# Sharing a chunk's jobs among its 16 steps by weight instead of by fixed counts, in a fused attention and mixture-of-experts kernel

## The chip, the cores and the metric

The kernel runs on one core of one Trainium2 chip. The metric is the device time of one execution in microseconds (us), lower is better. Times shown are of whole executions. The profile is of one execution, recorded by the hardware profiler. PE is TensorE, PEld its weight loads, DVE is VectorE, ACT is ScalarE, POOL is GpSimd and SP is SyncE, which here only issues DMAs.

## The reference, cut to what matters

```python
# attention: B=2, S=2048, E=256, H=16 heads of 16, relative positions clipped at 20
q, k, v = proj(Wq, bq), proj(Wk, bk), proj(Wv, bv)
idx = clip(pos[None, :] - pos[:, None], -20, 20) + 20
attn = softmax((q @ k.T + einsum(q, rel_k[idx])) / sqrt(16))
w = attn @ v + einsum(attn, rel_v[idx])
x = layernorm(x + w @ Wo.T + bo)
# experts: one routing per batch row, top 2 of 8 experts, 256 -> 1024 -> 256, gelu
x = layernorm(x + layernorm(x + sum_k weight_k * expert_k(x)) * gamma + beta)
```

## The kernel before

The program has four parts: small tables, the projections (to 250 us of the profile), the attention (250 to 2185 us) and the experts (to the end). The change touches only the attention.

The attention handles 2 x 4 groups of four heads, one after the other. A group's 2048 queries are four **chunks** of 512, numbered 0 to 3. A chunk has 16 **steps**, one for each tile of 128 keys, in the order that a table `ORDER` gives. In a step PE computes the transposed scores `st_ps` of four heads in two pairs (`second`, two matmuls of 512 columns for a pair; more and smaller ones where the tile meets the diagonal: `near`, L828, and `side`, L837), ACT takes exp of each pair to `pr` (L937), and PE multiplies `pr` of the step before with v (`values`, L856). POOL copies the diagonal band of `pr` to `pw`.

The exponent needs each row's maximum first. So the scores of a later chunk are also computed untransposed, one (head, query tile, key chunk) at a time, only for their maximum. That is the **job stream**, one list for the whole group (`STREAM`), worked through in a fixed order. Its kinds are:
- "m": 128 x 512 scores, one L810 matmul on PE, then DVE's maximum (L1034). Away from the diagonal this is one reduction (**plain**). Near the diagonal it is one or two reductions and a fused add-and-maximum over the window with the relative term (L1039; **windowed**). The windowed jobs come after most plain ones.
- "d": the relative products of two or three query tiles (L749, three short matmuls), copied by ACT (L915) and sent out by ACT with two DMAs; DVE only counts it.
- "r": three small transposes (L773) that turn the finished maxima into rows. They wait for the chain of five small DVE instructions (`split_rows`, L1077 to L1081) behind a chunk's last maximum. DVE copies them (L1043), SP sends them as three DMAs into `qs` (L632, semaphore `max_rows`), and the next chunk's first `second` waits for that.
- "w" and "t": relative values and the final transposes of the group before, in chunk 0 only.

A job uses one of three PSUM banks (`RING`), so PE can be at most three jobs ahead of DVE. PE runs its instructions in program order, and `chunk` interleaves them: in a step one job comes ahead of pair 0, one ahead of pair 1, two ahead of `values`, and the rest of the step's jobs behind it. In step 0 of a chunk all jobs come behind `values`. Which jobs a step gets is decided by `plan`. DVE works through the stream alone, so its own order doesn't depend on `plan`.

`PLAN_B` is chunk 0 (and `PLAN_B0` the first group's), `PLAN_C1` chunk 1, `PLAN_C2` chunk 2 and `PLAN_A` chunk 3, whose jobs belong to the next group. `PLAN_C2_END` is chunk 2 of the last group, whose chunk 3 has no jobs. A loop of seven rounds runs chunks 1, 2, 3 and the next group's chunk 0.

SP loads the next group's q, k and v over the present one's as soon as the present group no longer reads them. Two of these loads, in chunk 3 (`load_first`):

```python
hold(s_st, val(last, NST, 2 * (QT * LQ + NEAR)))   # NEAR = 5: both pairs of chunk 3's step 4 done
load_k(go, 0, 0, CH, s_knear)                      # six DMAs, L616
hold(s_st, val(last, NST, 2 * (QT * LQ + END)))    # END = 9: step 8 done
load_k(go, 1, P * NT, S, s_kend)
```

In `scores`, the first job of the next group that reads keys 0 to 511 (`m0`, key chunk 0, the fifth windowed job of `PLAN_A`) waits for `s_knear`, named `k_near_loaded`.

## Time and profile before

| | us |
|---|---|
| median of 3 executions | 2776.26 (2772.62 to 2783.86) |
| the profiled execution | 2780.79 |
| its span, first to last instruction | 2778.7 |
| busy PE / DVE / ACT / POOL | 2477.2 / 1797.3 / 1319.8 / 486.4 |
| attention, 250 to 2185 us | 1935 |

The span is what the rows below divide. 2.1 us of the profiled execution lie outside it. Busy time of PE is modelled at the end of each matmul: a matmul of 512 columns is shown as 0.38 to 0.39 us long, though the next can start 0.22 us after it began.

### The profile page before, as it was taken

The numbers are of one execution on the slowest core, as the hardware profiler recorded it, in microseconds if no ns is written. First come the engines' busy times: TensorE is split into PE (matmuls) and PEld (weight loads), VectorE is DVE, ScalarE is ACT, GpSimd is POOL, SyncE is SP. The second block draws the span as 40 slices with busy tenths as digits, with TensorE's granted clock in tenths as the row PEclk, the third lists the DMA queues.
The fourth block names the chain that finished last, engine by engine and source line by source line (L and its number), as shares of the span: only waits on it lengthen the run. The fifth ranks groups of instructions, "written<-read, shape, count | busy, mean of one in ns | idle before, by whom it ended". The sixth has DMA issues, their size and how long they took to land. (4 is left out here: it accounts for less than half of the span.)

```text
span 2778.7 us, 55011 instructions
## 1 busy us (share of the span) xinstructions
PE 2477.2 (89%) x17240; PEld 1152.2 (41%) x17240; DVE 1797.3 (65%) x4873; ACT 1319.8 (47%) x1541; POOL 486.4 (18%) x892
## 2 busy tenths in 40 slices
PE   4838999999999999999999999899999669989998
PEld 2412333433433343343334334333433346656666
DVE  3848887877777777777877777887786142432123
ACT  2512655455456545555654555565456422342222
POOL 1550211111122112111211121112122120001000
PEclk8966999999999999999999999999999879999999
DMA  4883223333422342442233234333321240001000
GB/s 159 273 235 88 59 63 79 79 79 85 85 64 66 77 81 52 99 91 68 65 81 78 53 69 106 78 69 76 82 51 44 50 132 16 8 23 61 8 8 16
DMA packets 391606, 212.23 MB, mean 76 GB/s; under 512 B 179319, under 2 KB 380539, under 8 KB 391291
## 3 DMA queue, kind: packets, MB, share of 16 engines
q1 hardware_dynamic: 299930, 167.31, 25.4%
q10 hardware_dynamic: 91360, 41.05, 5.6%
q8 instruction: 157, 2.57, 0.4%
q14 instruction: 159, 1.29, 0.2%
HBM read 124.83 MB, written 83.02 MB: 75 GB/s over the span
## 5 line engine op out<-in xcount | busy, mean ns | idle before, releaser
L1034 DVE TENSOR_REDUCE mx<-sc_ps 128x1 f32<-128x512 f32 (+5 forms) x2368 | 1260.1, 570 | 397.1 <-PE sc_ps L810 380.9
L937 ACT ACTIVATE pr<-st_ps 128x1024 f32<-128x1024 f32 x1024 | 1003.7, 1022 | 801.8 <-PE st_ps L830 453.6
L810 PE MATMUL sc_ps<-ks,qs 96*128 96x512 bf16 (+3 forms) x2432 | 718.8, 361 | 58.7 <-DVE on L1069 17.1
L830 PE MATMUL st_ps<-qs,ks 99*128 99x512 bf16 (+3 forms) x2304 | 621.3, 350 | 26.4 <-issue 18.2
L856 PE MATMUL o_ps<-pr,vs 128*32 128x512 f32 (+4 forms) x5120 | 557.5, 525 | 0.4 <-ACT pr L937 0.4
L986 POOL COPY pw<-pr 32x128 f32<-32x128 f32 (+3 forms) x752 | 230.0, 306 | 1259.4 <-ACT pr L937 1163.9
L810 PEld LDWEIGHTS sc_ps<-ks,qs 96*128 96x128 bf16 x2432 | 195.6, 98 | 571.9 <-DVE mx L1034 222.3
L830 PEld LDWEIGHTS st_ps<-qs,ks 99*128 99x128 bf16 x2304 | 215.4, 100 | 222.3 <-ACT pr L937 69.4
L1423 PE MATMUL hp_ps<-x1t,w1s 128*128 128x512 f32 x512 | 231.0, 604 | 21.6 <-ACT hid L1499 17.5
L1499 ACT ACTIVATE hid<-hp_ps,b1s 128x512 f32<-128x512 f32 x128 | 86.1, 686 | 273.9 <-PE hp_ps L1423 273.7
L1437 PE MATMUL op_ps<-w2s,hid 128*128 128x256 f32 x960 | 212.7, 383 | 0.0
L1620 DVE SCALAR_TENSOR_TENSOR y<-op_ps,wb,y 128x256 f32<-128x256 f32 x60 | 24.9, 477 | 280.0 <-PE op_ps L1437 280.0
L1039 DVE CUSTOM_DVE_ANT_0 near<-sc_ps,near 128x160 f32<-128x160 f32 (+1 forms) x704 | 203.9, 290 | 0.0
L1437 PEld LDWEIGHTS op_ps<-w2s,hid 128*128 128x128 f32 x960 | 184.6, 192 | 32.5 <-issue 7.6
L856 PEld LDWEIGHTS o_ps<-pr,vs 128*32 128x32 f32 x5120 | 110.7, 109 | 183.4 <-issue 122.6
L975 POOL TENSOR_TENSOR near<-near,mneg 128x2048 f32<-128x2048 f32 x32 | 115.4, 3607 | 366.1 <-PE sc_ps L810 245.7
L915 ACT ACTIVATE band_rows<-sc_ps 128x332 f32<-128x332 f32 (+1 forms) x215 | 109.7, 510 | 130.4 <-PE sc_ps L749 116.5
L1423 PEld LDWEIGHTS hp_ps<-x1t,w1s 128*128 128x128 f32 x512 | 96.8, 193 | 142.1 <-issue 108.1
L828 PE MATMUL st_ps<-ident,near 128*128 128x128 f32 x512 | 142.7, 279 | 2.6 <-ACT pr L937 1.8
L749 PE MATMUL sc_ps<-line,qs 96*128 96x166 bf16 x528 | 76.2, 243 | 42.8 <-DMA qs<-q_parts 31.4
L837 PEld LDWEIGHTS st_ps<-ident,side 128*32 128x32 f32 x1920 | 71.6, 110 | 95.9 <-issue 95.9
L837 PE MATMUL st_ps<-ident,side 128*32 128x32 f32 x1920 | 110.8, 201 | 0.0
(148 smaller groups left out, 1363.3 us busy)
## 6 DMA issues: line engine op xcount, KB each, us to landing
near<-skewed_rows SPq DMA_DIRECT2D x32, 1280.0 KB, 7.5
skewed_rows<-band_rows ACTq DMA_DIRECT2D x98, 220.5 KB, 2.8
skewed_rows<-band_rows ACTq DMA_DIRECT2D x117, 147.0 KB, 2.1
k_parts<-parts SPq DMA_DIRECT2D x64, 192.0 KB, 3.4
qs<-q_parts SPq DMA_DIRECT2D x192, 64.0 KB, 2.4
ks<-k_parts SPq DMA_DIRECT2D x144, 64.0 KB, 2.3
ks<-k_parts SPq DMA_DIRECT2D x48, 192.0 KB, 6.6
v_ones<-vst SPq DMA_DIRECT2D x64, 136.0 KB, 2.2
```

Source lines behind the costliest of these rows:

```text
L810: mm = pe.matmul(bank[:, a - lo:e - lo], qs[0:KR, qc, h, q0:q0 + P], ks[0:KR, kind, h, a:e], start=(i == 0), stop=True, skip_group_check=True)
L828: mm = pe.transpose(st[:, h, place:place + P], near[:, qc % 2, row + kt, HP:HP + P], ident[:, :])
L830: mm = pe.matmul(st[:, h, a - CH * qc:e - CH * qc], ks[:, kind, h, P * kt:P * kt + P], qs[:, qc, h, a - CH * qc:e - CH * qc], start=(i == ...
L837: mm = pe.matmul(st[rows:rows + HP, h, place:place + HP], side[:, qc % 2, TPC * h + qt - TPC * qc, :], ident[:, pick:pick + HP], start=Fal ...
L856: mm = pe.matmul(ops[HP * h:HP * h + HP, a - CH * qc:e - CH * qc], vs[:, kind, place:place + HP], pr[:, n % PRB, h, a - CH * qc:e - CH * q ...
L937: act.activation(pr[:, n % PRB, 2 * pair:2 * pair + 2, :], st[:, 2 * pair:2 * pair + 2, :], ACT.Exp).then_inc(s_exp, 1)
L975: pool.tensor_tensor(own, own, mneg[:, :].unsqueeze(2).to_broadcast([P, HG * TPC, P]), ALU.add).then_inc(s_less, 1)
L986: pool.tensor_copy(pw[a:e, :, lo:lo + m], pr[a:e, n % PRB, :, lo - CH * qc:lo - CH * qc + m]).then_inc(s_pw, 1)
L1034: ins = dve.tensor_reduce(mx[:, row, place:place + 1], bank[:, a:e], AX.X, ALU.max)
L1039: ins = dve.tensor_tensor_reduce(part, bank[:, a:e], part, 1.0, LOWEST, ALU.add, ALU.max, mx[:, row, place:place + 1])
L1423: mm = pe.matmul(hp[:, f % 2, :], w1s[:, k, kk, P * f:P * f + P], x1t[:, b, kk, CH * c:CH * (c + 1)], start=(kk == 0), stop=(kk == KE - 1))
L1437: mm = pe.matmul(op[:, k, i // 2, E * (i % 2):E * (i % 2) + E], hid[:, m % 2, f, P * i:P * i + P], w2s[:, k, f, :], start=(f == 0), stop=( ...
```

## The change

`plan` no longer takes counts. It gives each job a weight (7 for a plain "m", 11 for a windowed one, 2 for "d", 11 for "w", 17 for "t", 6 for "r") and puts a job into step `done * 16 // total`, where `done` is the weight of all jobs ahead of it in the chunk. The jobs, their order, the waits and every other function stay.

```diff
--- before.py
+++ after.py
@@ -560,26 +560,28 @@
         EARLY = 10
         LATE = EARLY + 72
 
-        def plan(counts, *runs):
-
-
+        def weight(job):
+
+            if job[0] == "m":
+                return 7 if row_pieces(job[2], job[4])[1] is None else 11
+            return {"d": 2, "w": 11, "t": 17, "r": 6}[job[0]]
+
+        def plan(*runs):
 
             jobs = [(o, at + i, job) for o, at, js in runs for i, job in enumerate(js)]
-            steps = []
-            for i in range(QT):
-                k = counts[min(i, len(counts) - 1)]
-                if 1 < len(jobs) <= k and jobs[-1][2][0] == "r":
-                    k = len(jobs) - 1
-                steps.append([jobs.pop(0) for _ in range(min(k, len(jobs)))])
-            assert not jobs, jobs
+            total, done = sum(weight(j[2]) for j in jobs), 0
+            steps = [[] for _ in range(QT)]
+            for one in jobs:
+                steps[min(done * QT // total, QT - 1)].append(one)
+                done += weight(one[2])
             return steps
 
-        PLAN_B = plan([4, 4, 5, 5, 6], (0, AT_B + K1, JB[K1:]), (0, AT_C, JC[:EARLY]))
-        PLAN_B0 = plan([6], (0, AT_B + len(JWT), JB0), (0, AT_C, JC[:EARLY]))
-        PLAN_C1 = plan([4, 5, 5], (0, AT_C + EARLY, JC[EARLY:LATE]))
-        PLAN_C2 = plan([5], (0, AT_C + LATE, JC[LATE:]), (1, AT_A, JA[:AHEAD]))
-        PLAN_C2_END = plan([5], (0, AT_C + LATE, JC[LATE:]))
-        PLAN_A = plan([4] * 8 + [5], (1, AT_A + AHEAD, JA[AHEAD:]), (1, AT_B, JB[:K1]))
+        PLAN_B = plan((0, AT_B + K1, JB[K1:]), (0, AT_C, JC[:EARLY]))
+        PLAN_B0 = plan((0, AT_B + len(JWT), JB0), (0, AT_C, JC[:EARLY]))
+        PLAN_C1 = plan((0, AT_C + EARLY, JC[EARLY:LATE]))
+        PLAN_C2 = plan((0, AT_C + LATE, JC[LATE:]), (1, AT_A, JA[:AHEAD]))
+        PLAN_C2_END = plan((0, AT_C + LATE, JC[LATE:]))
+        PLAN_A = plan((1, AT_A + AHEAD, JA[AHEAD:]), (1, AT_B, JB[:K1]))
         NONE = [[] for _ in range(QT)]
 
         V_CUT = (TPC, NT)
```

Steps 0 to 15 of each plan, worked out from the code; one letter is one job: m plain, M windowed, and d, r, w, t as above.

```
PLAN_B  before wmwm wmwm tmtmt mtmmm mmdmmm mmmdmm mmmmdm mmmmmd mmMMMM dMMMMM MdMMMM MMdMMM MMMMMm mrmmmm mmm -
        after  wmwmw mwmt mtmt mtmm mmmdmmm mmmdmmm mmmdmm mmmmdmm MMMM dMMMM MMdMM MMM MdMMM MMMM Mmmrm mmmmmm
PLAN_C1 before mdmm mmmmm mdmmm mmmmm dmmmm mmmmd mmmmm mMMdM MMMMM MMdMM MMMMM MMMMM MMmmr mmmmm mmm -
        after  mdmmmm mmmmdm mmmmm mmdmmm mmmmm dmmmmm mMMd MMMM MMM MdMM MMM MMM MMMM MMm mrmmm mmmmm
PLAN_C2 before mmmmm mdmmm mmmdm mmmmm dmmmm mmdmm mmmmd mmmmM MdMMM MMMdM MMMMM MMMMM Mrmmm mmmmm mm -
        after  mmmmm mdmmmm mmdmmm mmmdm mmmmm dmmmmm mdmmm mMMdM MMM MMdM MMM MMM MMM MMrm mmmmm mmmm
PLAN_A  before dmmm mmmm mdmm mmmm mmdm mMMM MMMd MMMM MMMMd MMMMM Mmmdm mmmmm mmmmm mmmrm mmmmm mm
        after  dmmmmm mmmdm mmmmm mmdmmM MMM MMd MMM MMM MMdM MMM MMmm dmmmm mmmmm mmmmm rmmmm mmmm
C2_END  before mmmmm mdmmm mmmdm mmmmm dmmmm mmdmm mmmmd mmmmM MdMMM MMMdM MMMMM MMMMM M r - -
        after  mmmmm mdmmm mmmdm mmmm mdmmm mmmdm mmmm mdmmm mMM dMMM MMM dMM MMM MMM MM MMr
```

PLAN_B0 changes in the same way, from six jobs a step to between three and seven. The changed file has two lines more, so L810 of before is L812 after.

The first place is PE in chunk 3. Before, these instructions stand from pair 1 of step 4 (the L830 that waits for `exp_done`): behind it a "d", a job and `values` of the step before, then step 5 begins, whose tile lies on the diagonal.

```order
L830 MATMUL st_ps<-qs,ks 128x512 [waits exp_done]
L830 MATMUL st_ps<-qs,ks 128x512
L598 REGISTER_ALU
L749 MATMUL sc_ps<-line,qs 128x166 [waits job_taken]
L749 MATMUL sc_ps<-line,qs 128x166 x2
L598 REGISTER_ALU
L810 MATMUL sc_ps<-ks,qs 128x512 [waits job_taken]
L856 MATMUL o_ps<-pr,vs 32x512 [waits exp_done]
L856 MATMUL o_ps<-pr,vs 32x512 x3
L598 REGISTER_ALU
L810 MATMUL sc_ps<-ks,qs 128x512 [waits job_taken]
L598 REGISTER_ALU
```

Step 5 follows, and in step 6 PE comes to the job that waits for `k_near_loaded`. These rows begin at the last job and `values` of step 5:

```order
L598 REGISTER_ALU
L810 MATMUL sc_ps<-ks,qs 128x512 [waits job_taken]
L598 REGISTER_ALU
L828 MATMUL st_ps<-ident,near 128x128 [waits max_taken_off,exp_done]
L830 MATMUL st_ps<-qs,ks 128x256
L830 MATMUL st_ps<-qs,ks 128x128
L828 MATMUL st_ps<-ident,near 128x128
L830 MATMUL st_ps<-qs,ks 128x256
L830 MATMUL st_ps<-qs,ks 128x128
L837 MATMUL st_ps<-ident,side 32x32 x4
L598 REGISTER_ALU
L810 MATMUL sc_ps<-ks,qs 128x512 [waits k_near_loaded,job_taken]
```

The same place after the change, again from pair 1 of step 4:

```order
L832 MATMUL st_ps<-qs,ks 128x512 [waits exp_done]
L832 MATMUL st_ps<-qs,ks 128x512
L600 REGISTER_ALU
L812 MATMUL sc_ps<-ks,qs 128x512 [waits job_taken]
L858 MATMUL o_ps<-pr,vs 32x512 [waits exp_done]
L858 MATMUL o_ps<-pr,vs 32x512 x3
L600 REGISTER_ALU
L812 MATMUL sc_ps<-ks,qs 128x512 [waits k_near_loaded,job_taken]
L600 REGISTER_ALU
```

The job that waits for `k_near_loaded` now stands one job and one `values` behind pair 1 of step 4, and the whole of step 5 stands behind it.

The second place is PE in the last group, at the end of chunk 2, before. The "r" (L773) is far ahead; these are steps 14 and 15, and then the first `second` of chunk 3, which waits for `max_rows`.

```order
L830 MATMUL st_ps<-qs,ks 128x512 [waits exp_done]
L830 MATMUL st_ps<-qs,ks 128x512
L830 MATMUL st_ps<-qs,ks 128x512 [waits exp_done]
L830 MATMUL st_ps<-qs,ks 128x512
L856 MATMUL o_ps<-pr,vs 32x512 [waits exp_done]
L856 MATMUL o_ps<-pr,vs 32x512 x3
L830 MATMUL st_ps<-qs,ks 128x512 [waits side_loaded1,max_rows,exp_done]
L830 MATMUL st_ps<-qs,ks 128x512
L830 MATMUL st_ps<-qs,ks 128x512 [waits exp_done]
```

After the change:

```order
L812 MATMUL sc_ps<-ks,qs 128x384 [waits job_taken]
L812 MATMUL sc_ps<-ks,qs 128x128
L832 MATMUL st_ps<-qs,ks 128x512 [waits exp_done]
L832 MATMUL st_ps<-qs,ks 128x512
L775 MATMUL sc_ps<-identb,mparts 16x128 [waits max_split,job_taken]
L775 MATMUL sc_ps<-identb,mparts 16x128 x2
L858 MATMUL o_ps<-pr,vs 32x512 [waits exp_done]
L858 MATMUL o_ps<-pr,vs 32x512 x3
L832 MATMUL st_ps<-qs,ks 128x512 [waits side_loaded1,max_rows,exp_done]
L832 MATMUL st_ps<-qs,ks 128x512
```

The "r" has moved from step 13 to step 15, and only one `values` stands between it and the wait for `max_rows`. On DVE, POOL and SP nothing moves; on ACT the copies of the "d" jobs move with their steps.

## Rows read from the trace of the kernel before

**Rows 1.** The page, the granted clock of PE in 40 equal slices, in tenths.
```profile
PEclk8966999999999999999999999999999879999999
```

**Rows 2.** Busy time by stretch: attention, then chunks 1, 2, 3, 0 of one round.
```profile
core 0: us, PE busy (x) PEld busy (x) DVE busy (x) ACT busy (x) POOL busy (x), PEclk, DMA share, GB/s
250.00:2185.00 1935.00, 1815.17 (x14697) 732.45 (x14697) 1456.12 (x4017) 1092.71 (x1226) 341.80 (x783) 0.98 0.32 71
807.00:864.60 57.60, 54.28 (x410) 21.33 (x410) 45.12 (x130) 34.13 (x39) 11.70 (x26) 1.00 0.25 60
864.60:922.30 57.70, 53.94 (x407) 20.71 (x407) 44.44 (x121) 34.22 (x39) 10.93 (x25) 1.00 0.36 80
922.30:979.60 57.30, 53.69 (x398) 20.70 (x397) 43.80 (x121) 33.99 (x39) 7.05 (x23) 0.97 0.36 86
979.60:1051.40 71.80, 66.35 (x671) 31.00 (x670) 55.58 (x148) 34.55 (x40) 13.57 (x25) 1.00 0.39 79
```

**Rows 3.** PE's waits in the attention: us in total, times, longest.
```profile
PE sc_ps L773 <- DVE mparts L1081: 42.5, 31, 2.3
PE st_ps L830 <- issue: 18.2, 7, 3.5
PE sc_ps L810 <- DVE mx L1034: 16.7, 68, 0.4
```

**Rows 4.** PE in order of time: start of chunk 2, then its "r".
```profile
866.18 0.82 PE L810 MATMUL sc_ps<-ks,qs 96*128 96x512 bf16 x3
867.35 0.39 PE L810 MATMUL sc_ps<-ks,qs 96*128 96x512 bf16 x1 [0.35 <-DVE mx L1034]
...
911.66 0.33 PE L773 MATMUL sc_ps<-identb,mparts 128*16 128x128 bf16 x3 [2.16 <-DVE mparts L1081]
```

**Rows 5.** DVE in order of time: plain maxima, windowed maxima, chain before "r".
```profile
813.27 3.07 DVE L1034 TENSOR_REDUCE mx<-sc_ps 128x1 f32<-128x512 f32 x5
...
852.79 0.55 DVE L1034 TENSOR_REDUCE mx<-sc_ps 128x1 f32<-128x224 f32 x2
...
853.53 0.52 DVE L1034 TENSOR_REDUCE mx<-sc_ps 128x1 f32<-128x352 f32 x1
...
854.42 0.25 DVE L1077 TENSOR_REDUCE mneg<-mx 128x16 f32<-128x96 f32 x1
...
855.34 0.17 DVE L1081 TENSOR_TENSOR mparts<-mrest,mparts 128x16 bf16<-128x16 f32 x1
```

**Rows 6.** By stretch: windowed steps 8 to 12 of chunks 1 and 0.
```profile
837.10:854.80 17.70, 17.54 (x138) 7.32 (x134) 16.05 (x78) 10.39 (x13) 3.65 (x12) 1.00 0.07 19
1020.00:1039.70 19.70, 19.00 (x157) 8.06 (x157) 17.75 (x74) 11.43 (x14) 5.21 (x17) 1.00 0.13 34
```

**Rows 7.** By stretch: the last steps of chunks 1, 2, 3 and 0.
```profile
854.80:864.60 9.80, 8.90 (x53) 2.47 (x49) 7.07 (x17) 5.81 (x6) 3.61 (x1) 1.00 0.02 4
908.10:922.30 14.20, 12.04 (x71) 3.29 (x67) 9.84 (x29) 7.84 (x9) 3.89 (x2) 1.00 0.12 30
966.40:979.60 13.20, 10.87 (x57) 3.18 (x53) 9.41 (x20) 5.89 (x7) 0.00 (x0) 0.87 0.01 1
1039.70:1051.40 11.70, 10.07 (x74) 3.16 (x66) 8.87 (x26) 5.90 (x6) 3.20 (x2) 1.00 0.04 7
```

**Rows 8.** PE in order of time, chunk 3: from pair 1 of step 4.
```profile
937.05 0.59 PE L830 MATMUL st_ps<-qs,ks 99*128 99x512 bf16 x2
...
938.01 1.07 PE L856 MATMUL o_ps<-pr,vs 128*32 128x512 f32 x8
...
943.93 0.39 PE L810 MATMUL sc_ps<-ks,qs 96*128 96x512 bf16 x1
```

**Rows 9.** SP's loads of `ks` at that place, and their landing.
```profile
937.88 2.74 SPq L616 DMA_DIRECT2D ks<-k_parts  x6
...
DMA to landing us min/median/max: 2.2/2.2/3.2
```

**Rows 10.** By stretch: just behind the "r" of chunk 3.
```profile
971.90:975.20 3.30, 3.30 (x9) 1.06 (x7) 1.98 (x3) 1.33 (x2) 0.00 (x0) 0.50 0.02 4
```

**Rows 11.** SP in order of time: the last group's rows of "r".
```profile
2142.72 2.49 SPq L632 DMA_DIRECT2D qs<-mt  x3
```

## The prediction

> **What bounds the kernel now.** I read the clock first: in the attention PE is at 2.4 GHz nearly throughout, with short falls [rows 1]. Then the busy times by stretch. In the attention PE is busy 1815 of 1935 us, DVE 1456 and ACT 1093. All four chunks look alike: PE leaves 3.3, 3.8, 3.6 and 5.5 us of them, 16.1 us of a round of 244.4 [rows 2]. So PE bounds the stage, and the change, which moves jobs between steps and removes none, can win only what PE now waits: 1935 - 1815 = 120 us as the profile shows it, and the short gaps that it hides behind the modelled ends. Third, who ends PE's waits: the chain ahead of "r" 42.5 us in 31 times, the loop's edge 18.2 in 7, and DVE's plain maxima, when the ring is full, 16.7 in 68 [rows 3]. Last, single places in order of time.
>
> The pace of each engine says what a job costs. PE begins the next of three plain jobs after (0.82 - 0.38) / 2 = 0.22 us [rows 4]. DVE takes five plain ones in 3.07 us, some 0.60 each, and a windowed one in 0.74 or 0.68 [rows 5]. The weights, 7 to 11, make a windowed job 1.57 times a plain one. On DVE it is some 1.17 times, and on PE about once. So the change doesn't level a step's time. It gives the plain steps six or seven jobs and the windowed ones three or four.
>
> **The change part by part**, for a round of the loop, of which there are seven.
>
> *Windowed steps* lose one or two jobs each. DVE is busy there 16.05 of 17.70 and 17.75 of 19.70 us, PE 17.54 and 19.00 [rows 6]. Both are nearly full. The visible idle time of PE is 0.16 + 0.70, so 0.9 is the least that is to be had. The most: each job may hide a gap of 0.39 - 0.22 = 0.17, and some 80 windowed jobs make 13.6. DVE is at 90%, so that a full ring is common, but PE's own work fills 99%. I take 4.0, nearer to the visible end.
>
> *Last steps.* They had few jobs or none and now have four to six. PE is idle there 0.90 + 2.16 + 2.33 + 1.63 = 7.0 us [rows 7]. Of that 42.5 x 4 / 31 = 5.5 is the wait ahead of "r" [rows 3], leaving 1.5, of which I take 1.2.
>
> *The "r" waits.* The chain is 855.51 - 854.42 = 1.1 us, behind the closing maximum [rows 5]. In chunk 2 PE waits 2.16 for it [rows 4], since DVE is three windowed jobs behind. With three jobs a step DVE isn't behind: 0.4 until it starts, 0.7 for the closing job, 1.1 for the chain, less 0.65 that PE spends on a pair and a job, is 1.5. In chunk 1 the "r" now comes a step after the closing job, and its wait goes. In chunks 3 and 0 plain jobs end the pass and little changes. I take 2.2 less in all; the bounds are 0 and 5.5.
>
> *First steps.* Chunks 1 and 3 get two more jobs in step 0, and chunk 0 three more in steps 4 to 7. There PE runs into the full ring, as it does now after three jobs, with 0.35 of idle time [rows 4]. Each such job costs 0.60 - 0.22 = 0.38 us of waiting, so 7 x 0.38 = 2.7 at most, 0 at least (what PE waits there it might have waited later). I take 2.3 more.
>
> *A new wait, the load of `ks` in chunk 3.* SP starts it when pair 1 of step 4 is done, issues six DMAs in 2.74 us from 937.88, and the last lands 2.2 to 3.2 us after its issue [rows 9]. That is 942.5 to 943.5. Now PE reaches the job that needs it at 943.93 [rows 8], so the load is hidden by about half a microsecond or a little more. After the change PE starts pair 1 of step 4 (937.05), then one job and one `values`: 0.44 + 0.3 + 1.0, and is at that job at 938.8. It waits 3.7 to 4.7 us, with pair 0 of step 5 behind it, and so ACT, and `values`. The start of the load moves with PE, so nothing makes it earlier. I take 4.5, as six landings have to be waited for.
>
> Behind the same wait, the next load (step 8 done) is needed two steps later, with some 5.6 us of PE work between: I cost it at nothing, and if that cover were short by one job it would be 0.2. The loads for the diagonal (`near`) are needed by DVE from step 3 on instead of 5, still over 10 us into the chunk. Nothing else changes on SP and POOL.
>
> *The clock.* Behind the "r" of chunk 3 PE ran 3.3 us at half the clock [rows 10], which lost 1.65 us. Behind that of chunk 2 in the same round it stayed at 1.00 [rows 2], after much the same wait, so it falls sometimes. The stage's mean of 0.98 is at most 39 us over the 21 waits of 2 us and more: 1.8 each. A wait of 4.5 us I give a full fall, 1.7, with 0 and twice that as bounds. The shorter wait in chunk 2 gives back 1.0. Together 0.7 more.
> The Trainium skill's "TensorE: Matmul & The Clock Gate", section "HAM oscillation — how this bites in real kernels", speaks against this change: a wait of PE for a DMA that comes back each round sends its clock back to half speed each time. By that rule all seven waits pay and the time is the 2777 below; if half of them stay at full speed, as the chunk 2 of the row did, it is 6 us less, 2771.
>
> Sum of a round: -4.0 - 1.2 - 2.2 + 2.3 + 4.5 + 0.7 = +0.1 us, for seven +0.7.
>
> *The first group's chunk 0* has no such load: a quarter of the first three terms, -1.9. *The last group*: chunks 1 and 2 gain about 2 in windowed and last steps. But the "r" of chunk 2 moves to the last step, and chunk 3 can't start before its rows have landed: 0.4 for DVE's copy, 2.49 for three issues [rows 11], and a landing of at least 2.2 like that in [rows 9], less 1.0 for the `values` between: +4.1. Here the bounds are 2 and 6. Together +2.1.
>
> The sum is +0.9 on the profiled execution's 2780.8. That execution is 4.5 us over the median of 2776.3, so I forecast 2777 us.
>
> **The rivals.** A measurement of this kernel tells about 0.5%, 14 us, from no change.
> - *Forecast, no change* (2762 to 2790): the gains in the windowed steps pay for the new wait. Chance 0.46.
> - *Faster: PE's busy time hides a VectorE bound.* If PE in the windowed steps really goes at DVE's pace, those steps give 9 instead of 4 and the first steps cost nothing: -9 - 1.2 - 2.2 + 4.5 + 0.7 = -7.2 a round, -50 in all, 2726. For it: DVE at 90% there. Against it: PE at 99%. Half-way is 2750. It decides from a gain of 6 a round in those steps. Chance 0.27.
> - *Slower: the load of `ks`.* The wait is 4.7, the clock falls for twice the time (3.3), and the windowed steps give only the visible 0.9: -0.9 - 0.5 - 1.5 + 2.7 + 4.7 + 3.3 = +7.8 a round, +55 in all, 2831; half-way 2804. For it: the load's cover is half a microsecond now, and five microseconds of PE work are taken from ahead of it. Against it: that nothing is hidden behind 0.39 us matmuls is unlikely. It decides when wait and clock together exceed all gains by 2 us a round. Chance 0.27.
> - *The change levels nothing.* If PE is the bound in every step, a job costs 0.22 wherever it stands, and only waits and ends move. That is the forecast with the first term at 0.9, not 4.0: +3.2 a round, 2799, the upper part of the range and within the case above.
>
> **How the numbers follow.** The time is that of the likeliest case. The range takes in half of each side's case: 2748 to 2804. Within 0.5% is 0.46, faster and slower 0.27 each. The likeliest case's own range is 2762 to 2790.
>
> **What the changed profile would show.** Right: L812 in chunk 3 waits for the load in `ks`, 3.7 to 4.7 us, seven times, and DVE and ACT are idle with it; the wait of L775 for the chain falls from 42.5 to about 27 us; PE in windowed steps stays above 95%; the last group's chunk 3 starts with a wait of 3 to 5 us. Wrong: no wait at the load, or PE's idle time in the windowed steps turning out to have been several microseconds a chunk, so that chunks 1 and 2 become shorter than 55 us, or longer than now, as the fuller plain steps run at DVE's pace.

## The result, and where the time went

| | before | after |
|---|---|---|
| median of 4 executions, us | 2774.44 (2769.20 to 2783.86) | 2846.95 (2844.76 to 2849.59) |
| the profiled execution, its span | 2780.79, 2778.7 | 2845.73, 2843.7 |
| first to last exp of the attention | 1933.7 | 1996.8 |

The ratio is 1.0258, with an interval from 1.0228 to 1.0288. The changed kernel is 72 us slower. The forecast was 2777, with a range that ended at 2804: it was wrong, and by far more than a measurement can tell. Of the profiled 65 us, 63 lie in the attention.

I read the views in the same order as before. The clock row of the page tells nothing: it reads 9 throughout the attention, as in [rows 1], since a slice of 71 us averages over more than a chunk:

```profile
PEclk8956999999999999999999999999999969999999
```

The busy times by stretch show it. These are the attention and chunks 1, 2, 3 and 0 of the same round as in [rows 2], and then four short stretches:

```profile
250.00:2248.00 1998.00, 1840.15 (x14699) 748.92 (x14699) 1466.85 (x4017) 1092.99 (x1226) 343.57 (x783) 0.95 0.31 69
815.40:881.80 66.40, 58.91 (x414) 21.76 (x411) 46.20 (x132) 34.19 (x39) 11.12 (x26) 0.90 0.22 53
881.80:938.50 56.70, 53.57 (x412) 21.10 (x409) 45.58 (x123) 34.15 (x40) 10.99 (x25) 1.00 0.38 81
938.50:1002.30 63.80, 56.41 (x401) 22.11 (x397) 43.94 (x122) 34.15 (x39) 7.10 (x23) 0.92 0.32 77
1002.30:1071.70 69.40, 65.23 (x675) 31.25 (x672) 54.70 (x147) 34.53 (x40) 14.14 (x25) 1.00 0.40 81
818.10:824.80 6.70, 3.53 (x12) 0.64 (x12) 0.00 (x0) 1.94 (x2) 0.00 (x0) 0.50 0.91 188
828.40:835.10 6.70, 6.70 (x28) 1.89 (x28) 3.54 (x6) 2.05 (x2) 0.29 (x1) 0.50 0.01 1
958.90:967.40 8.50, 5.03 (x38) 3.18 (x42) 1.76 (x10) 2.04 (x4) 0.00 (x0) 0.65 0.16 44
967.40:978.10 10.70, 10.70 (x114) 5.37 (x106) 6.77 (x31) 6.47 (x9) 3.69 (x12) 0.96 0.09 25
```

Chunks 2 and 0 have become shorter, as forecast. Chunks 1 and 3 have become longer by far, and both show a lower mean clock (0.90 and 0.92). The short stretches say where in them: at the very start of chunk 1, twice 6.7 us at half the clock, and in step 5 of chunk 3. Of the first 6.7 us PE is busy for only 3.53: the clock has fallen while PE still waits. Over the six rounds that are alike (the second to the seventh group's chunk 0 and what follows it) the means are, in us from the last exp of a chunk to the last of the next:

| | chunk 1 | chunk 2 | chunk 3 | chunk 0 | round |
|---|---|---|---|---|---|
| before | 59.5 | 59.0 | 57.0 | 71.8 | 247.3 |
| after | 66.3 | 56.8 | 63.6 | 69.3 | 256.0 |

Then who ends PE's waits (in us in total, times, longest), which answers to [rows 3]:

```profile
PE st_ps L832 <- issue: 37.6, 8, 5.4
PE sc_ps L775 <- DVE mparts L1083: 32.7, 23, 2.0
PE sc_ps L812 <- DVE mx L1036: 29.9, 82, 0.8
PE sc_ps L812 <- DMA ks<-k_parts: 25.9, 7, 3.7
```

The wait for the load of `ks` is new, 3.7 us in each of seven rounds: this one was forecast. The wait put down to "issue" has doubled from 18.2 to 37.6 us: this one was not. Its place is the edge of the loop, where the first instruction of chunk 1 stands behind the jump back. There are six such jumps. (Of the 18.2 us 14.8 are theirs, of the 37.6 us 31.6. The rest is one wait of 3.5 us at the start of the attention in both kernels and, after the change, 2.5 us in the last group, shown below.) PE's idle time at them was 2.1 to 2.7 us before, 2.46 in the mean, and is 5.1 to 5.4 now, 5.27 in the mean.

PE in order of time at one of these edges, before and then after:

```profile
804.28 1.04 PE L830 MATMUL st_ps<-qs,ks 99*128 99x512 bf16 x4
805.24 1.07 PE L856 MATMUL o_ps<-pr,vs 128*32 128x512 f32 x8
808.77 1.03 PE L830 MATMUL st_ps<-qs,ks 99*128 99x512 bf16 x4 [2.46 <-issue]
```

```profile
814.36 1.07 PE L858 MATMUL o_ps<-pr,vs 128*32 128x512 f32 x8
815.36 0.60 PE L812 MATMUL sc_ps<-ks,qs 96*128 96x512 bf16 x2
821.27 1.89 PE L832 MATMUL st_ps<-qs,ks 99*128 99x512 bf16 x4 [5.30 <-issue]
```

And SP in order of time at the same places. Before, then after:

```profile
805.64 0.39 SPq L649 DMA_DIRECT2D near<-skewed_rows  x1
```

```profile
812.58 1.79 SPq L634 DMA_DIRECT2D qs<-mt  x3
814.81 0.39 SPq L651 DMA_DIRECT2D near<-skewed_rows  x1
```

Both programs let SP load the diagonal's rows for chunk 2 (`near`, 1280 KB) once the last pair of chunk 0 is done. Before, only `values` stands between that pair and the jump: PE's branch is recorded at 804.70, 0.9 us ahead of the load. After, jobs stand there too: the branch is at 815.33, 0.5 us behind the load. Behind a jump, the trace has a packet of 16 KB of the kind "instruction" (queue 8), and PE goes on 1.8 us after it ends. Before, it begins at 805.67, 1.0 us behind the branch, and takes 1.3. After, it begins at 818.25, 2.9 us behind the branch. The DMA queues between the branch and that packet, after (queue, kind: packets, MB, share of 16 engines), then during the packet, then before from its branch on:

```profile
q1 hardware_dynamic: 819, 0.52, 67.6%
```

```profile
q1 hardware_dynamic: 616, 0.39, 112.4%
q8 instruction: 1, 0.02, 5.4%
```

```profile
q1 hardware_dynamic: 56, 0.04, 11.3%
q8 instruction: 1, 0.02, 3.5%
```

After the change 819 data packets have gone out before PE's instructions come; before it, 56 in all, and those behind the packet's start. So the packet of instructions comes late where SP's data goes out first.

Over the six jumps the wait can be taken apart. From its branch to its first instruction PE needs 4.08 us before and 5.90 after, since the packet begins 2.9 us behind the branch instead of 1.15. And when it branches, it still has 1.61 us of work ahead of the jump to finish before, but only 0.64 after, as its last jobs stand right ahead of the jump. The wait is the difference: 4.08 - 1.61 = 2.47 us, and 5.90 - 0.64 = 5.26. So 1.8 of the 2.8 us that it grew by are the late packet, and 1.0 is the work that no longer covers it.

The Trainium skill's "Runtime: NRT & Kernel Launch", section "Instruction fetch mechanics", says that instructions are refilled in blocks of 16 KiB over a DMA queue, that this is mostly hidden, and that a taken branch can force such a fetch before execution goes on. The trace agrees: a packet of that size behind each jump, and 2.46 us of idle PE there before and 5.27 after.

The forecast wait, PE and SP in order of time in chunk 3:

```profile
957.60 1.07 PE L858 MATMUL o_ps<-pr,vs 128*32 128x512 f32 x8
962.37 0.58 PE L812 MATMUL sc_ps<-ks,qs 96*128 96x512 bf16 x1 [3.70 <-DMA ks<-k_parts]
962.75 0.42 PE L830 MATMUL st_ps<-ident,near 128*128 128x128 f32 x1
```

```profile
957.69 2.74 SPq L618 DMA_DIRECT2D ks<-k_parts  x6
```

It is where and as long as it was worked out from [rows 8, 9]. What follows it is not: the diagonal step's small matmuls take 0.42 in place of 0.27 us, as PE is at half clock for 6.8 us at each of the seven waits. Each fall begins 0.6 to 1.2 us before the wait ends.

Last, the last group. Its "r" now stands next to chunk 3, and PE waits once more behind it, for 2.5 us:

```profile
2206.20 0.27 PE L775 MATMUL sc_ps<-identb,mparts 128*16 128x128 bf16 x2 [1.72 <-DVE mparts L1083]
...
2209.93 1.16 PE L832 MATMUL st_ps<-qs,ks 99*128 99x512 bf16 x4 [2.54 <-issue]
```

Adding up the records of the granted clock, PE spent 61.4 us of the attention at half clock before, in 14 stretches, and 170.7 after, in 29. (One more stretch begins ahead of the attention and reaches 8 to 11 us into it in every kernel here; it is left out, here and below.) Not all of it can cost time: in 26.7 of the 170.7 us PE waited anyway, in the edge's and the load's waits above all, for 0.8 of the 61.4. With PE at work the half clock grew from 60.6 to 144.0 us.

### The profile page after: what moved, and what is told of

Its sections match the earlier page's. It is cut to its first block and busy times, and to the rows that moved or that the text cites. A ratio compares the mean times of both kernels' runs of the same rounds, so it can differ in the third digit from the quotient of the medians.

```text
span 2843.7 us, 55011 instructions
## 1 busy us (share of the span) xinstructions
PE 2505.5 (88%) x17240; PEld 1170.7 (41%) x17240; DVE 1808.2 (64%) x4873; ACT 1320.0 (46%) x1541; POOL 488.0 (17%) x892
## 5 line engine op out<-in xcount | busy, mean ns | idle before, releaser
L812 PE MATMUL sc_ps<-ks,qs 96*128 96x512 bf16 (+3 forms) x2432 | 736.8, 363 | 93.4 <-DVE mx L1036 30.1
L832 PE MATMUL st_ps<-qs,ks 99*128 99x512 bf16 (+3 forms) x2304 | 632.3, 356 | 42.3 <-issue 37.6
L858 PE MATMUL o_ps<-pr,vs 128*32 128x512 f32 (+4 forms) x5120 | 569.2, 535 | 0.4 <-ACT pr L939 0.4
L812 PEld LDWEIGHTS sc_ps<-ks,qs 96*128 96x128 bf16 x2432 | 200.3, 98 | 664.8 <-DVE mx L1036 247.7
L832 PEld LDWEIGHTS st_ps<-qs,ks 99*128 99x128 bf16 x2304 | 221.2, 101 | 202.6 <-issue 68.4
L1425 PE MATMUL hp_ps<-x1t,w1s 128*128 128x512 f32 x512 | 233.3, 609 | 21.1 <-ACT hid L1501 16.7
L1425 PEld LDWEIGHTS hp_ps<-x1t,w1s 128*128 128x128 f32 x512 | 97.5, 194 | 143.3 <-issue 109.1
L830 PE MATMUL st_ps<-ident,near 128*128 128x128 f32 x512 | 145.1, 283 | 0.0
```

Of the source, the lines that this page charges most:

```text
L812: mm = pe.matmul(bank[:, a - lo:e - lo], qs[0:KR, qc, h, q0:q0 + P], ks[0:KR, kind, h, a:e], start=(i == 0), stop=True, skip_group_check=True)
L830: mm = pe.transpose(st[:, h, place:place + P], near[:, qc % 2, row + kt, HP:HP + P], ident[:, :])
L832: mm = pe.matmul(st[:, h, a - CH * qc:e - CH * qc], ks[:, kind, h, P * kt:P * kt + P], qs[:, qc, h, a - CH * qc:e - CH * qc], start=(i == ...
L858: mm = pe.matmul(ops[HP * h:HP * h + HP, a - CH * qc:e - CH * qc], vs[:, kind, place:place + HP], pr[:, n % PRB, h, a - CH * qc:e - CH * q ...
L1425: mm = pe.matmul(hp[:, f % 2, :], w1s[:, k, kk, P * f:P * f + P], x1t[:, b, kk, CH * c:CH * (c + 1)], start=(kk == 0), stop=(kk == KE - 1))
```

## The experiments

All times stand beside runs of the kernel before on the same chip. e1 to e4 each put one thing back in the changed kernel or fill or move one wait in it, e5 to e7 go on from what they left open, e8 to e11 put one plan at a time into the kernel before, and e12 adds a filler to e8. "Edge" is PE's mean idle time at the six jumps, "near keys" its mean wait for the load of `ks`, "steps 0-3" the first four steps of chunk 1 in the mean of six rounds, "half clock" the total in the attention. All but the ratio are read from one profiled execution of each kernel.

| run | ratio to before | edge | near keys | steps 0-3 | half clock | attention |
|---|---|---|---|---|---|---|
| before | 1 | 2.46 | 0 | 17.8 | 61.4 | 1933.7 |
| after | 1.0258 | 5.27 | 3.7 | 26.1 | 170.7 | 1996.8 |
| e1, chunk 3 old | 1.0077 [1.0051, 1.0102] | 5.27 | 0 | 23.9 | 112.6 | 1950.9 |
| e2, chunk 0 old | 1.0172 [1.0155, 1.0189] | 2.30 | 3.7 | 19.1 | 126.3 | 1976.1 |
| e3, `ks` wait filled | 1.0205 [1.0166, 1.0244] | 5.41 | filled | 25.3 | 116.1 | 1976.4 |
| e4, `near` later | 1.0171 [1.0149, 1.0193] | 3.46 | 3.7 | 21.6 | 150.2 | 1977.2 |
| e5, chunks 0, 3 old | 1.0042 [1.0026, 1.0057] | 2.21 | 0.1 | 21.7 | 122.9 | 1951.4 |
| e6, and C2_END old | 1.0039 [1.0023, 1.0055] | 2.2 | 0 | 21.1 | 105.8 | 1943.5 |
| e7, 15 steps in chunk 0 | 1.0162 [1.0144, 1.0180] | 1.72 | 3.7 | 17.7 | 129.7 | 1975.8 |
| e8, before + chunk 2 | 0.9968 [0.9957, 0.9979] | 2.2 | 0.1 | 17.3 | 68.3 | 1927.3 |
| e9, before + chunk 1 | 1.0072 [1.0046, 1.0098] | 2.19 | 0 | 21.4 | 92.2 | 1948.5 |
| e10, before + chunk 0 | 1.0054 [1.0034, 1.0073] | 5.37 | 0 | 21.9 | 99.0 | 1947.3 |
| e11, before + chunk 3 | 1.0162 [1.0133, 1.0191] | 2.21 | 3.7 | 16.2 | 105.8 | 1970.6 |
| e12, e8 + "r" wait filled | 0.9920 [0.9892, 0.9948] | 2.2 | 0.3 | 15.7 | 10.2 | 1905.4 |

Where the near keys are given as 0.1 or 0.3, PE waited for the load in one of the seven rounds (in e12 in four), for 0.3 to 0.9 us: the half microsecond of cover that the prediction found is used up there.

**e1: chunk 3 with the old counts.** `counted` is the old `plan` under a new name.

```diff
-        PLAN_A = plan((1, AT_A + AHEAD, JA[AHEAD:]), (1, AT_B, JB[:K1]))
+        PLAN_A = counted([4] * 8 + [5], (1, AT_A + AHEAD, JA[AHEAD:]), (1, AT_B, JB[:K1]))
```

> The changed kernel, with chunk 3 alone (PLAN_A) handed out by the fixed counts of before. Theory, the new wait for the load of ks with the fall of the clock behind it is what chunk 3 lost: chunk 3 goes from 63.4 back to about 57 us, 6.2 x 7 = 43 us less, about 2804 us. Rival, the fuller plain steps are what costs (six jobs in steps 0): only the two extra jobs of step 0 count, some 2 us a round, about 2833 us.

2802.12 us (2793.88 to 2806.85). The first theory's number is met. With this plan alone put back 45 us go, or 1.81 points of the ratio; what the edge costs stays, and its row reads as in the changed kernel:

```profile
PE st_ps L844 <- issue: 37.6, 8, 5.4
```

**e2: chunk 0 with the old counts.**

```diff
-        PLAN_B = plan((0, AT_B + K1, JB[K1:]), (0, AT_C, JC[:EARLY]))
+        PLAN_B = counted([4, 4, 5, 5, 6], (0, AT_B + K1, JB[K1:]), (0, AT_C, JC[:EARLY]))
```

> The changed kernel, with chunk 0 (PLAN_B) handed out by the fixed counts of before, so that its step 15 is empty. Theory, jobs in the last step of the loop's body bring TensorE to the branch after SP has started the load of near, and the instruction fetch stands behind that load: the wait at the loop's edge goes from 5.4 back to 2.5 us, chunk 1 from 65.3 to 59 to 60, chunk 0 loses its gain of 2.5: -3.5 x 7 = -25, about 2822 us. Rival, chunk 1 is longer because its own steps 0 and 1 hold six jobs: chunk 1 stays at 63 or more and the time goes up by chunk 0's lost gain, 2850 to 2865 us.

2827.27 us (2825.20 to 2827.77), 5 us over the theory's number and 23 below the rival's range. The edge's wait is back at its old size, though chunk 1 has kept its even shares, and the near keys' wait is untouched:

```profile
PE sc_ps L824 <- DMA ks<-k_parts: 26.0, 7, 3.7
PE st_ps L844 <- issue: 19.8, 8, 3.5
```

Chunk 0 takes 72.1 us for 69.3, chunk 1 59.3 for 66.3. So the plan of chunk 0 gained 2.8 us in its own chunk and lost 7.0 in the next.

**e3: the near keys' wait filled with matmuls.** They write the bank that the waiting job overwrites.

```diff
                     if job == next(j for j in jobs if j[2] == chunk):
+                        if s is s_knear and not isinstance(go[0], int):
+                            for _ in range(16):
+                                pe.matmul(bank[:, :], qs[0:KR, qc, h, 0:P], ks[0:KR, 1, h, CH:2 * CH],
+                                          start=True, stop=True, skip_group_check=True)
                         pe.wait_ge(s, all_parts)
```

> The changed kernel, with 16 matmuls of 512 columns that nothing uses put on TensorE just ahead of its wait for the load of ks in chunk 3, in seven rounds. They take 3.5 us at 2.4 GHz, about the length of the wait, so the time is not shortened but TensorE is not idle. Theory, the clock's fall of 6.8 us behind that wait costs half its length: 3.4 x 7 = 24 us less, about 2823 us. Rival, the fall costs nothing because other engines pace these steps: 2847 us, or a few more where the filling runs past the landing.

2832.82 us, between the theory (2823) and the rival (2847), with a wide spread (2825.41 to 2848.02), so its ratio alone doesn't tell it well from the changed kernel. The trace does. The filler lies over the whole wait, and the job follows at full speed:

```profile
952.73 3.63 PE L808 MATMUL sc_ps<-ks,qs 96*128 96x512 bf16 x16
956.41 0.39 PE L816 MATMUL sc_ps<-ks,qs 96*128 96x512 bf16 x1
```

The half clock behind it is gone. Chunk 3 takes 61.1 us in place of 63.6, with 3.4 us at half clock in place of 10.2: 2.5 us for 6.8, or 0.37 us for each microsecond at half clock. About 1.0 of the 6.8 us lay in the wait itself; for each microsecond with PE at work it is 0.43. The 3.7 us of wait itself are still paid.

**e4: SP's `near` load held until chunk 1's first pair is done.**

```diff
+                hold(s_st, val((g, 0), NST, 2 * QT + 1))
                 load_near((g, 0), 2, ((g, 0), 1))
```

> The changed kernel, with SP's load of near in chunk 1 held until TensorE has done the first pair of chunk 1, that is until it is past the loop's edge. Theory, the fetch of instructions behind the branch waits for the load's packets: the wait at the edge goes from 5.4 to about 2.5 us, and the clock's falls behind it (13.6 us) shrink to 3.4 or none: 2.9 + 5 = 8 a round, about 2792 us. Rival, the edge is longer because the engines now branch nearly together: the wait stays at 5 us and the time at 2847.

2825.76 us (2823.43 to 2833.41), between the two. The wait at the edge shrinks from 5.27 to 3.46 us, not to 2.5, and one of the two stretches at half clock behind it goes:

```profile
809.45 0.60 PE L813 MATMUL sc_ps<-ks,qs 96*128 96x512 bf16 x2
813.57 1.88 PE L833 MATMUL st_ps<-qs,ks 99*128 99x512 bf16 x4 [3.52 <-issue]
```

The load accounts for two thirds of the growth, and for all of the late packet: over the six jumps the packet begins 1.17 us behind the branch (1.15 before), and PE needs 4.09 us from the branch to its first instruction (4.08 before). The last third is the other part found above: the branch, here at 809.41, still finds only 0.64 us of PE's work ahead of the jump, for 1.61 before. That part stays as long as the jobs stand there. The hold also starts the load later, so chunk 1 isn't otherwise as it was; chunk 2 takes 58.5 us for 56.8.

**e5 and e6: both chunks old, then the last group's chunk 2 too.**

```diff
+        PLAN_B = counted([4, 4, 5, 5, 6], (0, AT_B + K1, JB[K1:]), (0, AT_C, JC[:EARLY]))
+        PLAN_A = counted([4] * 8 + [5], (1, AT_A + AHEAD, JA[AHEAD:]), (1, AT_B, JB[:K1]))
# e6 as well:
+        PLAN_C2_END = counted([5], (0, AT_C + LATE, JC[LATE:]))
```

> The changed kernel with the old counts for chunk 0 and chunk 3 (PLAN_B, PLAN_A); chunks 1, 2 and the last group's chunk 2 keep the even shares. Theory: the two losses are apart and add up, 45 us for the near-key wait in chunk 3 and 20 us for TensorE's wait at the loop's edge: 2847 - 45 - 20 = 2782, edge wait about 2.5 us a round, no near-key wait, between 2772 and 2790. Rival: each loss is part of one common loss of clock, so that the two together save less than their sum: 2795 to 2802, with over 120 us at half clock in the attention.

> As the one before, with the last group's chunk 2 (PLAN_C2_END) on the old counts too, so that only chunks 1 and 2 of the loop and the last group's chunk 1 have even shares. Theory: the last chunk of the last group waits for its rows for 3.5 us less and ends at about 36 instead of 42 us, of which 1.4 us come back in the chunk ahead of it: 4 to 5 us faster than the one before, about 2777. Rival: the end hides it behind what follows the attention: no difference.

2796.38 us (2787.13 to 2801.88) and 2793.80 (2783.40 to 2798.32). For e5 I had expected 2782: the two losses don't add up. The rival is met in both its numbers, 2795 to 2802 us and over 120 us at half clock (122.9). Both waits are back at or near their old size, and still 14 us are left. The trace shows where: chunk 1's first four steps take 21.7 us for 17.8 before. In e6, chunk 3 of the last group is back from 42.8 to 36.1 us, chunk 2 ahead of it 1.1 shorter; the two profiles differ by 7.0 us in their spans, the medians by only 2.6, which is no more than their spread: between the theory's 4 to 5 us and no difference these runs don't decide.

**e7: chunk 0's jobs over 15 steps.**

```diff
-                steps[min(done * QT // total, QT - 1)].append(one)
+                steps[min(done * n // total, n - 1)].append(one)
...
+        PLAN_B = plan((0, AT_B + K1, JB[K1:]), (0, AT_C, JC[:EARLY]), n=QT - 1)
```

> The changed kernel, with chunk 0's jobs in even shares over its first 15 steps instead of 16, so that its last step has none. Theory: what matters at the loop's edge is that nothing is served in the last step, so that TensorE reaches its branch before the query and near loads fill the queues: its wait there is 2.5 instead of 5.4 us, chunk 1 takes about 60 instead of 66 us, chunk 0 at most 70.5; the time is 2805 to 2820. Rival: the wait at the edge hangs on how the whole of chunk 0 is served, as the old counts gave it, and not on its last step: 5 us of wait, 2840 to 2850.

2826.05 us (2822.84 to 2828.80), 6 us above the theory's range and 14 below the rival's. The edge is as the theory has it, even shorter than before (PE has 2.17 us of work left when it branches), and at three of the six jumps, the one below among them, what ends the wait is, by the profile, no longer the fetch but ACT:

```profile
815.35 1.03 PE L832 MATMUL st_ps<-qs,ks 99*128 99x512 bf16 x4
816.30 1.06 PE L858 MATMUL o_ps<-pr,vs 128*32 128x512 f32 x8
818.98 1.03 PE L832 MATMUL st_ps<-qs,ks 99*128 99x512 bf16 x4 [1.61 <-ACT pr L939]
```

Chunk 1 takes 57.8 us. So it is what stands in chunk 0's last step that makes the wait. But chunk 0 takes 71.6, not 70.5 at most: nearly all of its gain is gone with the jobs of the last step, and chunk 3 takes 64.7 for 63.6. The whole is no better than e2.

**e8 to e11: one plan at a time in the kernel before.** `weighed` is the new `plan` under another name; for each run one of these lines is changed.

```diff
+        PLAN_C2 = weighed((0, AT_C + LATE, JC[LATE:]), (1, AT_A, JA[:AHEAD]))       # e8
+        PLAN_C1 = weighed((0, AT_C + EARLY, JC[EARLY:LATE]))                        # e9
+        PLAN_B = weighed((0, AT_B + K1, JB[K1:]), (0, AT_C, JC[:EARLY]))            # e10
+        PLAN_A = weighed((1, AT_A + AHEAD, JA[AHEAD:]), (1, AT_B, JB[:K1]))         # e11
```

> The kernel before, with even shares by weight in chunk 2 of the loop alone (7 rounds). Theory, the sum in the prediction: the windowed steps give 1.9 us a round and nothing comes after: 2780 - 13 = 2767. Rival: what the served steps give is lost again in stretches of lower clock, as chunk 2 took 58.1 and 59.3 us where chunk 0 or chunk 3 had the old counts, against 59.0 before: 2776 to 2783.

> The kernel before, with even shares by weight in chunk 1 of the loop alone. Theory: behind the loop's edge the first two steps of the chunk serve 12 jobs in place of 9, TensorE waits in step 1 for 1.2 us instead of 0.4, and the stretch at half clock there grows; chunk 1 takes 61 to 62 instead of 59 to 59.5 us, and with the last group's chunk 1 (57.6 instead of 54.8) the time is 2782 + 12 to 20 = 2794 to 2802. Rival, the sum in the prediction: chunk 1 is neutral by itself, 2777 to 2785, and the rest of e6 comes from chunks 1 and 2 together.

> The kernel before, with even shares by weight in chunk 0 (PLAN_B) alone. Theory: the change of that chunk alone brings the wait at the loop's edge from 2.5 to over 5 us a round, with half the clock behind it; chunk 0 gets 2.5 us shorter, chunk 1 about 5 longer: 2782 + 10 to 22 = 2792 to 2804. Rival: the wait at the edge needs the other plans too (SP's loads come by the whole round), and chunk 0 alone gains: 2765 to 2780.

> The kernel before, with even shares by weight in chunk 3 (PLAN_A) alone. Theory: the wait for the near keys, 3.8 us a round, and the half clock behind it, are this plan's alone: 2782 + 35 to 45 = 2817 to 2827. Rival: the wait comes as chunk 3 starts earlier by what chunk 2's even shares gave, so that it is under 2.5 us here: 2782 + 15 to 25.

Measured 2773.57, 2796.39, 2792.24 and 2821.00 us, against 2781.91 before for the first and 2778.22 for the others: -0.32, +0.72, +0.54 and +1.62%. The last three lie within their theories, e8 between theory (2767) and rival (2776). Chunk 2's even shares do gain by themselves, 2.0 us a round in its own chunk (57.0 for 59.0). The other three lose, and the four add up to +2.56%, beside the changed kernel's 2.58. Their intervals are 0.1 to 0.3 points to either side, and the changed kernel has two new plans more (the first group's chunk 0 and the last group's chunk 2), so that they agree this closely is luck; they agree within half a point.

e10 has the edge's wait with everything else as before. SP's load and PE there:

```profile
806.06 0.39 SPq L665 DMA_DIRECT2D near<-skewed_rows  x1
```

```profile
806.61 0.60 PE L826 MATMUL sc_ps<-ks,qs 96*128 96x512 bf16 x2
812.49 1.89 PE L846 MATMUL st_ps<-qs,ks 99*128 99x512 bf16 x4 [5.28 <-issue]
```

e9 shows what chunk 1 loses without it. Busy times of its steps 0 to 3, then 4 to 15:

```profile
807.90:829.70 21.80, 18.99 (x95) 6.22 (x95) 12.01 (x19) 9.09 (x11) 1.18 (x2) 0.77 0.51 118
829.70:869.80 40.10, 39.39 (x321) 15.59 (x314) 32.61 (x111) 25.04 (x29) 10.65 (x24) 1.00 0.08 21
```

Steps 4 to 15 take 40.1 us for 41.7 before, in every run with the new plan. But that isn't all gain: the first four steps now hold 23 jobs for 19, and four jobs fewer behind them are already 0.9 us at PE's 0.22 each. Steps 0 to 3 take 21.4 for 17.8, at a mean clock of 0.77: right at the edge the clock falls in five of six rounds in both kernels, mostly for 3.4 us, and with the new plan it falls once more, for 6.8, in step 1 of every round. Ahead of that second fall PE has served the six jobs of step 0 and waits until DVE frees a bank of the ring of three:

```profile
816.24 0.39 PE L826 MATMUL sc_ps<-ks,qs 96*128 96x512 bf16 x1 [0.81 <-DVE mx L1050]
```

In chunk 3, whose step 0 got six jobs too, the clock falls in step 1 in six of seven rounds of the changed kernel and of e11, and in none of the kernel before. That the wait for the ring brings these falls is not shown. Chunk 1 as a whole takes 61.6 us for 59.5, with 5.1 us more at half clock; at 0.38 us each (e12) that is 1.9 of the 2.0. By this estimate the new plan without the clock neither gains nor loses in chunk 1.

**e12: the wait ahead of "r" filled**, on top of e8.

```diff
                 elif kind == "r":
 
+                    for _ in range(16):
+                        pe.matmul(bank[:, 0:RW], t["line"][:, 0:P], t["line"][:, :],
+                                  start=True, stop=True, skip_group_check=True)
                     pe.wait_ge(s_mready, val(go, QC, job[1] + 1))
```

> As the kernel before with even shares in chunk 2 alone (2773.6), and 16 matmuls of constants by TensorE ahead of each wait for the chunk's maxima (jobs r), which fill most of its 2.2 us; their products are overwritten by the transposes behind. Theory: what follows those waits at half clock, 3.4 us in most rounds behind chunks 2 and 3, goes: 1.7 us for each of some 12 stretches, 2753 to 2765. Rival: the filling comes later than the maxima in some rounds, and the falls have another cause: 2770 to 2780.

2755.61 us (2745.36 to 2758.48), 0.9920 of before, whose median on that chip is 22.6 us more: the theory's range, and the fastest kernel here. PE around one such wait, and busy times of the attention and of chunks 1, 2, 3 and 0 of one round:

```profile
906.72 1.31 PE L788 MATMUL sc_ps<-line 96*128 96x166 bf16 x16
908.61 0.33 PE L792 MATMUL sc_ps<-identb,mparts 128*16 128x128 bf16 x3 [0.58 <-DVE mparts L1100]
```

```profile
250.00:2158.60 1908.60, 1823.98 (x15193) 765.35 (x15193) 1458.68 (x4017) 1091.11 (x1226) 343.72 (x784) 0.99 0.32 72
800.00:858.50 58.50, 56.75 (x426) 22.62 (x426) 45.23 (x130) 34.21 (x39) 11.69 (x26) 0.97 0.25 60
858.50:916.20 57.70, 55.72 (x422) 22.27 (x423) 44.57 (x121) 34.18 (x39) 10.94 (x25) 0.97 0.36 79
916.20:972.80 56.60, 53.63 (x415) 21.57 (x415) 43.96 (x122) 33.89 (x38) 7.05 (x23) 1.00 0.35 87
972.80:1045.00 72.20, 67.48 (x687) 32.06 (x686) 55.56 (x148) 34.47 (x40) 13.48 (x25) 1.00 0.39 79
```

The filler adds 496 matmuls and lets nothing start earlier: it lies over 1.3 us of the wait, and 0.58 us are left. What goes is the half clock: 10.2 us in place of e8's 68.3, in three stretches in place of 15. The attention is 21.9 us shorter: 0.38 us for each microsecond at half clock, the price that e3 gave. Even behind the edge, which isn't filled, the fall happens only once in six times, for four in six in e8 and five in the kernel before. The one thing near it that the filler changed is chunk 0's "r", about 10 us ahead of the edge; so that seems to count there too, which no run shows by itself.

## Why the prediction was wrong, by its own steps

A round of the loop was forecast at +0.1 us and came out at 256.0 - 247.3 = +8.7. Two places of the sum fail: the loop's edge, put at nothing, and the clock, put at 0.7. The gains fail too, less plainly. Set beside the sum, with the clock priced at e12's 0.38 us for each of the 10.0 us a round by which the half clock with PE at work grew (an estimate):

| us a round | forecast | measured |
|---|---|---|
| load of `ks` | +4.5 | +3.7 |
| the loop's edge | 0 | +2.8 |
| the clock | +0.7 | +3.8 |
| windowed and last steps, "r" and first steps together | -5.1 | -1.6, what is left |

At 0.43, e3's price, the last two rows are +4.3 and -2.1.

By place it is simpler. Chunks 2, 3 and 0 together came out at -2.2 + 6.6 - 2.4 = +2.0 us; chunk 1 at +6.8, of which its first four steps, the edge with them, are +8.4 and the rest -1.6.

One sum is slightly off: half-way between 2777 and 2726 is 2751, where the prediction has 2750 and starts its range at 2748. The miss lies on the other side.

- **Windowed and last steps, and the "r" waits** (-4.0, -1.2, -2.2). Right in sign, and too large by what the runs can tell. They can't be measured one by one. Whole chunks that no new wait disturbs gained 2.0 to 2.2 us (chunk 2) and 2.4 to 2.8 (chunk 0). In chunk 1 nothing is left once the clock is taken off (e9), as its 1.6 us in steps 4 to 15 are in part jobs moved ahead of them. PE stayed above 95% in the windowed steps, as foreseen: 97.5 and 98.3% in steps 8 to 12 of chunks 1 and 0. The row of the chain reads 32.7 us in 23 times against [rows 3], for 27 foreseen: chunk 1's is gone, chunk 2's is 1.7 us (1.5 foreseen), chunk 3's 2.0.
- **First steps** (+2.3). The step was right in sign and too small in chunk 1. It counted a job at DVE's pace and nothing more. In e9, where only that chunk is changed, the first four steps lose 3.6 us in the loop. The chunk's half clock grows by 5.1 us, which at e3's price is 1.9 of them; another 0.9 are four jobs more at PE's 0.22.
- **The load of `ks`** (+4.5). Right in place and mechanism, 3.7 us in seven rounds, the lower bound. The last of the six landed 2.2 us after its issue; before the change that one took 3.2, and the 4.5 lay nearer to that.
- **The clock** (+0.7). The term that was mis-sized most. The half clock grew by 109 us, 15.6 a round; at the 0.37 that e3 gives, that is 5.8 us a round. This counts half clock in which PE waited anyway; without it the growth is 83 us in the attention and 10.0 in a round, and the price 3.8 us at 0.38. The sentence "a wait of 4.5 us I give a full fall, 1.7" took a fall at the length of [rows 10], 3.3 us. At the longer waits it lasts 6.8, and behind the edge it falls again after 3.5 us. I had priced a fall by its count and not by its length. The Trainium skill's rule that was weighed there (in "TensorE: Matmul & The Clock Gate", section "HAM oscillation — how this bites in real kernels": a wait for a DMA that comes back sends the clock to half speed each time) holds here, in seven of seven rounds of the changed kernel. How long the fall lasts isn't fixed by the wait: with the same 3.7 us it is 3.4 us in three of the seven rounds of e11.
- **The loop's edge** was the step that failed altogether. I read 18.2 us for it in [rows 3] (14.8 are the six jumps, the rest is the attention's first wait) and then let it drop out of the sum: "Nothing else changes on SP and POOL". SP's instructions indeed don't change, but they are released by PE's last pair, and the last step was given six jobs, four of them between that pair and the jump. Jobs in last steps were booked as a gain of 1.2. Here they put the jump behind SP's load and leave PE less work to cover the jump with. In e10, where only chunk 0 is changed, that is 2.9 us more of wait and, with this wait and the clock, 4.1 us more in steps 0 to 3 of chunk 1, against the 2.8 us that chunk 0 gains.
- **The first and last group** (-1.9 and +2.1). The first was -2.6. In the last, chunk 3 begins with the foreseen wait, but of 2.5 us and not 3 to 5, and chunks 1 to 3 take 152.3 us for 144.2: +8.1. Chunk 1 there is 3.5 longer, though no jump stands ahead of it, with 6.8 us at half clock for none.

The slower rival had part of the mechanism, wait and clock on the load of `ks` and small gains, and put 2831 on it. It has no edge and put the load's wait at 4.7 for 3.7, so its number is near for partly wrong reasons. What gives each plan its weight are the runs e8 to e11, where it alone is put in.

What stays open: with the edge's wait at 2.2 to 2.3 us both times, steps 0 to 3 of the same new chunk 1 take 19.1 us in e2 and 21.7 in e5, with 5.1 and 10.8 us at half clock in the chunk. The two differ only in chunk 3's plan, a chunk and more earlier. Six rounds of that are 16 us, about as much as the 0.51 points (14 us) that are missing when both parts are taken out together (2.16 points) and not one at a time (2.67). So what happens earlier seems to count for the clock, as behind the edge in e12; what it is, no run here tells.

## What to carry to other kernels

When work is moved to the end of a loop's body, look at what the last instruction ahead of it releases on other queues: a bulk load that starts before the jump delays the instructions behind it, here by 1.8 us. And look at how much of the engine's own work is left when it branches, since that covers the jump: 1.6 us before, 0.6 after. Price a wait of TensorE by what follows it at half clock as well as by its length, here 0.37 to 0.38 us for each microsecond of half clock, and fill a wait that can't be removed: 16 spare matmuls ahead of each "r" brought 0.48 points more, 13 us, where even shares brought 0.32 in the one chunk that suited them. Before sharing out work by a weight, find the one job that waits for a load timed by the steps.

## What the runs showed of the hardware that was not expected

- From the branch of a jump back to its next instruction PE needs 3.8 to 4.1 us in the mean in every kernel here whose bulk load starts behind the branch, with one instruction packet of 16 KB that takes 0.9 to 1.6 us. Where the load starts first it is 5.9 to 6.1 us, with the packet about 2.9 us behind the branch for 1.0 to 1.2. How much of this is idle time hangs on the work left when PE branches: 2.17 us of it leave 1.72 idle (e7), 1.61 leave 2.46 (before), and 0.64 leave 3.46 (e4).
- Stretches at half clock differ in length by place: in the kernel before mostly 3.4 us behind waits of 2.1 to 2.7 us, and in the changed one 6.8 at the load's 3.7, and at the edge's 5.3 twice 6.8, with 3.5 us between them. It is no fixed rule: one 2.5 us wait at the edge before is followed by 13.7 us of half clock, another of the same length by none. One microsecond of half clock cost 0.37 to 0.38 us in e3 and e12, 0.43 in e3 where only time with PE at work is counted.
- With 1.3 us of matmuls whose results nobody reads ahead of each "r", where PE waited up to 2.3 us, the granted clock stayed at 2.4 GHz in all but 10.2 us of the attention, for 68.3 without them.
